# The first unit's query and key projections placed in the block of value projections ahead of each attention loop

**Profiler page.** One profiled execution on the slowest core, in us unless ns is written; L12 is line 12 of the kernel. 1 busy time (PEld: TensorE's weight loads), 2 busy tenths in 40 slices (PEclk: granted clock), 3 DMA queues, 4 the chain that ended last, 5 costly groups with the idle time before them and its releaser, 6 DMA issues. The chain is left out here.

```text
span 1428.4 us, 39322 instructions
## 1 busy us (share of the span) xinstructions
PE 1405.8 (98%) x14538; PEld 972.8 (68%) x14538; DVE 1120.5 (78%) x3005; ACT 1074.2 (75%) x2625; POOL 638.0 (45%) x920
## 2 busy tenths in 40 slices
PE   8999999999999999999999999998999999999998
PEld 7666766766666666766666676676667667666666
DVE  6777887887887887887887887767878778878875
ACT  5877777777777777777777777767777777777775
POOL 2344544544544544544444444443445445444442
PEclk9999999999999999999999999999999999999998
DMA  2000000000000000000000000100000000000001
GB/s 56 21 2 7 7 2 7 8 2 7 8 2 8 5 4 7 5 5 8 2 7 7 2 4 2 29 0 5 2 7 8 2 7 8 2 7 4 2 2 31
DMA packets 19581, 11.05 MB, mean 8 GB/s; under 512 B 7864, under 2 KB 19136, under 8 KB 19392
## 3 DMA queue, kind: packets, MB, share of 16 engines
q1 hardware_dynamic: 19392, 8.53, 2.2%
HBM read 7.48 MB, written 1.05 MB: 6 GB/s over the span
## 5 line engine op out<-in xcount | busy, mean ns | idle before, releaser
L407 POOL TENSOR_SCALAR a_prob<-a_prob,a_recip 128x128 f32<-128x128 f32 (+7 forms) x768 | 567.3, 752 | 699.8 <-DVE a_recip L688 698.8
L590 ACT ACTIVATE a_prob<-a_prob,a_neg_max 128x128 f32<-128x128 f32 (+7 forms) x768 | 595.2, 775 | 141.9 <-DVE a_neg_max L668 135.8
L668 DVE CUSTOM_DVE_ANT_0 a_prob<-scores,att_rel 128x128 f32<-128x128 f32 (+7 forms) x768 | 550.1, 754 | 119.7 <-PE scores L484 119.4
L528 PE MATMUL O<-a_PT,att_V 128*64 128x512 f32 (+3 forms) x2304 | 433.8, 498 | 0.0
L511 PEld LDWEIGHTS TP<-ident,a_prob 64*128 64x128 f32 x4040 | 249.2, 138 | 135.3 <-issue 127.8
L511 PE MATMUL TP<-ident,a_prob 64*128 64x64 f32 x4040 | 308.2, 230 | 0.9 <-POOL a_prob L407 0.7
L484 PE MATMUL scores<-a_Kh,a_Qh 64*128 64x512 f32 (+3 forms) x1152 | 287.2, 393 | 4.6 <-DVE a_Ql L656 2.8
L599 ACT ACTIVATE a_PT<-TP 128x128 f32<-128x128 f32 (+3 forms) x382 | 187.2, 490 | 104.6 <-PE TP L511 51.7
L484 PE MATMUL scores<-a_Kl,a_Qh 64*128 64x512 f32 (+3 forms) x1152 | 256.9, 345 | 0.0
L484 PE MATMUL scores<-a_Kh,a_Ql 64*128 64x512 f32 (+3 forms) x1152 | 251.9, 344 | 0.0
L528 PEld LDWEIGHTS O<-a_PT,att_V 128*64 128x64 f32 x2304 | 140.3, 136 | 161.4 <-issue 114.6
(11 more groups left out here) (125 smaller groups left out, 1613.4 us busy)
## 6 DMA issues: line engine op xcount, KB each, us to landing
x<-L_attn_inputs SPq DMA_DIRECT2D x4, 256.0 KB, 4.8
att_raw<-L_attn_W_qkv SPq DMA_DIRECT2D x16, 64.0 KB, 2.6
att_raw<-L_attn_W_qkv SPq DMA_DIRECT2D x32, 32.0 KB, 1.9
att_w_o<-L_attn_W_out SPq DMA_DIRECT2D x16, 64.0 KB, 2.0
out<-x SPq DMA_DIRECT2D x1, 1024.0 KB, 5.1
a_wv<-L_attn_W_qkv SPq DMA_DIRECT2D x1, 512.0 KB, 5.8
a_wv<-L_attn_Wv SPq DMA_DIRECT2D x1, 512.0 KB, 3.5
att_raw<-L_attn_Wq SPq DMA_DIRECT2D x8, 64.0 KB, 2.0
```

Source lines behind the costliest of these rows:

```text
L407: nc.gpsimd.tensor_scalar(p, p, self.recip[:, h, e % 4:e % 4 + 1], 0.0, ALU.mult, ALU.add)\
L528: mm = nc.tensor.matmul(core.O[h * D:(h + 1) * D, lo:512], self.V[:, b * QT + k, j * D:(j + 1) * D], self.PT[g][:, h, k, lo:512], start=(k ...
L590: nc.scalar.activation(p[:, 0:nk], p[:, 0:nk], ACT.Exp, bias=self.neg_max[:, h, e % 4:e % 4 + 1], scale=-1.0, accum_out=self.row_sum[:, h, ...
L668: nc.vector.tensor_tensor_reduce(out=self.prob[h][s % 4][:, 0:nk], in0=core.S[h][:, 0:nk], in1=self.rel[:, SEQ - nk:SEQ], scale=-slope / 8 ...
```

**Timings so far.**

| what | value |
|---|---|
| median of 3 executions | 1428.88 us (1427.43 to 1429.96) |
| the profiled execution, its own time | 1430.22 us |
| its span | 1428.4 us |
| busy: TensorE, VectorE, ScalarE, GpSimd | 1405.8, 1120.5, 1074.2, 638.0 us |
| TensorE busy in 24.50:37.90 (value products of the first block) | 13.38 of 13.40 us |
| TensorE busy in 37.90:42.00 (into the first loop) | 1.66 of 4.10 us |
| TensorE busy in 966.00:970.00 (into the second loop) | 1.75 of 4.00 us |
| TensorE busy in 80.00:100.00 (within the first loop) | 20.00 of 20.00 us |
| starts of the matmuls of the first two projections | 38.93, 39.23, 39.46, 39.70, 39.93, 40.16 us |
| granted TensorE clock, in each of these stretches | 1.00 |

**Reference program.**

```python
x = x + attn0(layernorm(x))        # softmax(q k^T / 8 + slope*rel, causal) v, then W_out
x = x + ffn0(layernorm(x))         # (silu(x Wg) * (x Wu)) Wd, int weights / 127
x = x + attn1(layernorm(x))        # the same without slopes, with a bias bo
x = x + moe(layernorm(x))          # top-2 of 8 experts; an expert over its capacity is dropped whole
```

**Patch.** All four projections of unit 0 leave the loop and stand behind value products 10 to 13 of the block before it, one behind each, writing to the banks PJ and O in turn; their high and low parts follow the moves 10 to 13 on ScalarE and VectorE. The tiles that hold the parts are allocated for the whole program instead of per loop. In `begin` only, the sums and squares of norm group 2 go from ahead of the first two moves to behind them and behind the rounding of group 1.

```diff
@@ class AttentionMemory (Qh0 .. Kl1 allocated here, no longer in loop_memory)
@@ def projected(self, s)
-        if t not in (0, 2) or not 0 <= u < self.units:
+        if t not in (0, 2) or not 1 <= u < self.units:
...
+    def first_bank(self, m):
+        return (self.core.PJ, self.core.O)[m % 2][:]
+
+    def first_project(self, pe, m):
+        pe.wait_ge(self.w_ready, 1)
+        wait(pe, self.split_lo, m - 1)
+        self.products(0, m, self.first_bank(m))
+
+    def first_hi(self, act, m):
+        act.wait_ge(self.projects, m + 1)
+        self.core.nc.scalar.activation(self.split_of(0, m)[0][:], self.first_bank(m), ACT.Copy)\
+            .then_inc(self.split_hi, 1)
+
+    def first_lo(self, dve, m):
+        hi, lo = self.split_of(0, m)
+        dve.wait_ge(self.split_hi, m + 1)
+        self.core.nc.vector.tensor_tensor(lo[:], self.first_bank(m), hi[:].bitcast(F32), ALU.subtract)\
+            .then_inc(self.split_lo, 1)
...
+    def products(self, u, m, out):    # the three matmuls of project(u, m), unchanged
...
@@ tensor, scalar and vector of the loop, each
-        for m in range(2):
-            project(0, m)
...
@@ begin, vector
-            dve.wait_ge(x_loaded[2], 16)
-            norm.stats(dve, 2)
             val.dve_move(dve, 0)
             val.dve_move(dve, 1)
             norm.rest(dve, 1)
+            dve.wait_ge(x_loaded[2], 16)
+            norm.stats(dve, 2)
...
             for t in range(10, NT):
                 val.dve_move(dve, t)
+                if t < 14:
+                    att.first_lo(dve, t - 10)
@@ begin, scalar
-            norm.square(act, 2)
             val.act_move(act, 0)
             val.act_move(act, 1)
             norm.round(act, 1)
+            norm.square(act, 2)
...
             for t in range(10, NT):
                 val.act_move(act, t)
+                if t < 14:
+                    att.first_hi(act, t - 10)
@@ begin, tensor
                 val.product(pe, t)
                 if t in (1, 5, 9):
                     norm.turn(pe, 1 + t // 4)
+                if 10 <= t < 14:
+                    att.first_project(pe, t - 10)
@@ middle: the same three additions at t = 10 to 13, on tensor, scalar and vector
```

More of the change, by code:

```diff
@@ L206, in __init__ @@
         self.w_o = [sb(f"w_o{k}", [P, C]) for k in range(2)]
+        self.Qh0, self.Ql0 = ([sb(f"{n}{k}", [P, 512], F32R) for k in range(2)] for n in ("Qh0", "Ql0"))
+        self.Kh0, self.Kl0 = ([sb(f"{n}{k}", [P, 512], F32R) for k in range(2)] for n in ("Kh0", "Kl0"))
+        self.Qh1, self.Ql1 = (sb(n, [P, 512], F32R) for n in ("Qh1", "Ql1"))
+        self.Kh1, self.Kl1 = (sb(n, [P, 512], F32R) for n in ("Kh1", "Kl1"))
 class Attention:
@@ L219, in __init__ @@
         self.w_hi, self.w_lo, self.w_o = memory.w_hi, memory.w_lo, memory.w_o
+        self.Qh0, self.Ql0, self.Kh0, self.Kl0 = memory.Qh0, memory.Ql0, memory.Kh0, memory.Kl0
+        self.Qh1, self.Ql1, self.Kh1, self.Kl1 = memory.Qh1, memory.Ql1, memory.Kh1, memory.Kl1
         self.w_q, self.w_k, self.w_out, self.slopes = w_q, w_k, w_out, slopes
@@ L254, in sb @@
             return ctx.enter_context(nc.sbuf_tensor(f"{name}_{n}", shape, dt))
[L256 to L259, removed]
         self.prob = [[sb(f"prob{h}{i}", [P, SEQ]) for i in range(4)] for h in range(2)]
@@ L430, in distances @@
                                 base=SEQ - P, pattern=[[-1, SEQ]], channel_multiplier=1).then_inc(ready, 1)
+    def first_bank(self, m):
[14 more added lines that the diff above has]
+    def products(self, u, m, out):
+        nc = self.core.nc
+        p, b, k = u // BATCH, u % BATCH, (u // BATCH) % 2
+        part, half = 1 - m % 2, m // 2
+        tok = slice(b * SEQ + half * 512, b * SEQ + (half + 1) * 512)
+        nc.tensor.matmul(out, self.w_hi[k][:, part, :], self.xh[:, tok], start=True, stop=False)
+        nc.tensor.matmul(out, self.w_lo[k][:, part, :], self.xh[:, tok], start=False, stop=False)
+        nc.tensor.matmul(out, self.w_hi[k][:, part, :], self.xl[:, tok], start=False, stop=True)\
+            .then_inc(self.projects, 1)
     def tensor(self, pe):
@@ L437, in project @@
         def project(u, m):
-            p, b, k = u // BATCH, u % BATCH, (u // BATCH) % 2
-            part, half = 1 - m % 2, m // 2
-            tok = slice(b * SEQ + half * 512, b * SEQ + (half + 1) * 512)
+            p, half = u // BATCH, m // 2
             if m == 0:
@@ L444, in project @@
                 wait(pe, self.split_lo, self.split_count(u, m) - 2 + 1)
-            elif u > 0:
+            else:
                 wait(pe, self.maxed, 2 * (QT * u - 1) + m % 2 + 1)
-            else:
-                wait(pe, self.split_lo, self.split_count(u, m) - 2 + 1)
             if m != 2:
@@ L452, in project @@
                     self.wait_emptied(pe, self.fill["turn", e, 1, 1])
[L453 to L457, removed]
+            self.products(u, m, core.S[m % 2][:, 512:1024])
         def scores(s):
```

**Outcome.** The edit hardly moved the run time (+0.14%).

The changed kernel takes 1430.81 us (median of 22 executions, 1428.32 to 1434.59) against 1429.07 us (1426.93 to 1430.24) for the kernel before, timed with it: a ratio of 1.0014, 95% interval 1.0008 to 1.0021. Ratios here are estimated from all executions, so they need not be the quotient of the two medians. It is slightly slower, by about 2 us, and its times spread twice as wide. The profiled execution took 1430.85 us, its span is 1429.0 us.

What follows compares the result with a forecast made beforehand. TensorE, full inside both loops, sets the end, so only idle time at a boundary can be won. The terms -1.4 + 0.3 + 0.5, about -0.6 us, gave 1428.2 us, between 1425.6 and 1430.4.

Steps and rivals of the forecast that it cites:

- 1.4 us won at the second loop: Second loop's head: scores of step 0 start sooner and moved projections free step 0; about 1.4 us gained and kept.
- 0.3 lost at the first: First loop's head: later weight loads delay casts and GpSimd's normalization, so transposes of step 0 start about 0.3 us later.
- 0.5 lost by the new norm order: First block: gap at product 2 closes, but product 4 starts no sooner and product 5 about 0.5 us later.
- The projections in the block: Blocks of value products: four projections add 2.75 us to a TensorE without idle time; splits fit beside the moves.
- What they take away at the loop's head: Loop's head: the 3.04 us that scores of step 0 wait behind projections 0 and 1 and their splits goes.
- these scores gain 0.3 us on the block: Loop's head: 3.04 us of wait goes and 2.75 comes, so scores of step 0 start about 0.3 us sooner.

Runs made afterwards that it cites:

- fillers throughout: The changed kernel with idle transposes behind value product 3, both blocks of value products and the scores of steps 0 and 1 of both loops: 1433.72 us.

**Why the prediction was wrong.**

**The main cause.** The forecast was 1428.2 us: 1.4 us won at the second loop, 0.3 lost at the first and 0.5 lost by the new norm order, in which the sums and squares of norm group 2 (the third group of four tiles) follow the first two moves of value products. Measured were 1430.81 us. The new order turned TensorE gaps of 1.52 and 0.21 us into one of 2.07 us, and behind it TensorE ran at half clock, from about 22 to 26 us. With the norm order alone the kernel took 1431.22 us, a ratio of 1.0015 (1.0006 to 1.0024) to the kernel before, the whole of the measured 1.0014 (1.0008 to 1.0021); with the projections moved and the old norm order it took 1429.65 us, 1.0007 (0.9998 to 1.0016), not told from the kernel before. From the transposes of norm group 1 to those of group 2 the new order cost 1.43 us by itself and 1.45 us in the changed kernel (9.88 against 8.43); with 16 transposes of the identity that nobody reads in the gap, and no other edit, 0.21 us were left and the granted clock stayed at 1.00. That the half clock is most of this cost is shown by the traces of this stretch; in the whole time, 1429.79 us and 1.0007 (0.9998 to 1.0016) with the gap filled, the interval overlaps that without the fill.

**What failed: the whole sum was priced at the full clock.** The kernel before has a granted clock of 1.00 in every stretch that was read for the prediction, and the sum holds no term for a fall in a kernel whose idle time the change itself moves. The term for the norm order, 0.5 us by waits alone, had the right mechanism: product 2 sooner, product 4 no sooner, product 5 later because sums, squares and variance of the group end later. The wait was 0.2 us where the clock was held; the clock added 1.2. The Trainium skill, "TensorE: Matmul & The Clock Gate", section "What's actually happening", says that a gate lowers the clock when the array has been idle. The trace agrees for this gap, with a granted clock of 0.57 in the 4 us behind it and 1.00 in the 4 us that hold it. A gap behind which the clock falls is thus paid twice, as idle time and in what follows.

**The second loop was to gain 1.4 us.** Where the clock held it did: in the profile of the changed kernel the same TensorE work starts 3.92 us later than before inside the first loop and 2.52 inside the second, steps 0 to 3 of the head took 4.95 us instead of 6.03, and the scores of step 1 started 0.14 us behind the first head's maxima, where they had come 1.07 us behind even the second head's. But with the projections moved and the norm order left alone the head took 6.43 us, and with only the second loop's projections moved 6.38 us, both at half clock for some 3 us behind step 1. The projections that were taken out of the head had filled TensorE there. Moved ahead of both loops with the old norm order they gave a ratio of 1.0007 (0.9998 to 1.0016), ahead of the second alone 1.0005 (0.9996 to 1.0014): no gain, where the forecast's terms make it 1.1 and 1.4 us. All nine heads that kept their projections in the profiles stayed at full clock; of the five without them, fillers aside, four fell.

**The projections in the block were priced rightly.** Four of them add 2.75 us to a TensorE without idle time, at full clock, and the splits fit beside the moves: from 26 to 43.3 us TensorE had no idle time. What they take away at the loop's head was right too: from the start of the last value matmul to the scores of step 0 it was 4.49 us before and is 1.45 now (42.92 to 44.37), 3.04 us less, and in the second loop 4.50 and 1.45. So these scores gain 0.3 us on the block, as forecast.

**The first loop was to lose 0.3 us to the casts of the feed-forward weights.** It lost 1.44 in the profile of the changed kernel: from the transposes of norm group 2 to a projection well inside the loop it took 42.11 us instead of 40.67. The wait was there as named: TensorE's weight load for the first transposes of probabilities stood 0.65 us for GpSimd's normalization, which follows the casts. The casts started at 48.63 us, 5.39 later than before instead of 2.75, because the loop itself began late: its loads were issued 5.44 us later (44.33 against 38.89). Behind these transposes 0.79 us more were lost (16.68 us to that projection instead of 15.89), at half clock until 53 us. With the projections moved and the old norm order the loss was only 0.12 us (40.79), although the clock fell there too, from about 43 to 47 us. So in the profile of the changed kernel the projections won at the second loop about what they lost at the first, and the loss in the first block was left.

**What stays open.** Half clock over value products 0 and 1, from about 12 to 15 us, cost the profiled execution of the changed kernel 1.59 us (4.46 us from product 0 to the transposes of group 1, 2.87 before). It lies ahead of all that the change reorders, was in three profiles with the norm order and missing in two others with it (one of these had the gap ahead of product 0 filled) and in three without it. The traces show another difference, at the very start: the program opens with 46 transposes of the identity and then waits for the gate weights. TensorE stood idle at that wait for 1.13 us with the norm order alone, 0.98 with fillers throughout, 0.24 in the changed kernel and 0.24 with the second loop's projections alone, and at most 0.11 in the other four profiles. The first three of these had the half clock, no other profile had. So it seems to go with how an execution starts, not with the change; no run sets the two apart, and the 1431.22 us with the norm order alone may hold a part of it. Filling the gap ahead of product 0 as well lowered the median by 1.1 us, which two overlapping intervals do not tell from chance. The parts also add up to more than the whole (1.0015 and 1.0007 against 1.0014), within their intervals.

**What to carry to other kernels.**

Taking work out of the head of a stage, or gathering small gaps of TensorE into one, is worth its waits only if the granted clock holds behind it; a clock of 1.00 in the profile before does not show what the kernel after will get. Look for the longest gap that the new order makes, and for stretches that it leaves with little but short matmuls, and weigh what runs behind them at half speed before counting the idle time that the order closes elsewhere. Where a run is off by more than its waits explain, print the granted clock by short stretches first, and fill the suspected gap with a counted number of idle transposes: that separates the clock from the wait in one trace.

**What the runs showed of the hardware.**

- A gap of 1.52 or 1.53 us ahead of value product 2 was followed by the full clock in the three profiles with the old norm order, one of 2.07 us ahead of product 4 by half clock in both profiles that had it unfilled. The length of one gap does not settle it: with the 1.41 us ahead of product 0 unfilled the clock fell in three profiles and held in four. The loop heads without projections had only pieces of 1.05, 0.36 and 0.42 us with short matmuls between, and four of five fell.
- It is not the same in every execution: the same code over value products 0 and 1 ran at half clock in some profiles and at full clock in others, and the second head of the changed kernel held its clock where the same head in two other kernels lost it. The times of the changed kernel go with the clock, from 1428.32 us at a mean granted clock of 0.996 to 1434.59 at 0.990. The Trainium skill, "TensorE: Matmul & The Clock Gate", section "What's actually happening", calls the number of slow matmuls at a kernel's start run-variable. The traces agree: the 46 transposes that open the program took from 6.56 to 7.84 us in the eight profiles.
- A 128x128 fp32 transpose of the identity started every 0.106 us at full clock, so a filler has to be counted by a measured spacing: 28 of them overran a gap of 2.07 us by about 0.9 us, 16 left 0.32 us of it.
